# A macaron transformer layer on 8 cores: the transposing DMAs issued by ACT instead of SP

**Trace summary.** One profiled execution on the slowest core, in us unless ns is written; L12 is line 12 of the kernel. 1 busy time (PEld: TensorE's weight loads), 2 busy tenths in 40 slices (PEclk: granted clock), 3 DMA queues, 4 the chain that ended last, 5 costly groups with the idle time before them and its releaser, 6 DMA issues.

```text
span 2995.9 us, 65786 instructions; the slowest of 8 cores (2989.0 to 2995.9 us)
## 1 busy us (share of the span) xinstructions
PE 2937.8 (98%) x24592; PEld 1647.6 (55%) x24874; DVE 1078.4 (36%) x1923; ACT 1403.0 (47%) x1549; POOL 316.7 (11%) x559
## 2 busy tenths in 40 slices
PE   7999999999999999999999999999999999999999
PEld 3458448544464464554654446446455465747556
DVE  4443122554433424424355443342442431313321
ACT  2110110223777777777722377777777772010110
POOL 2112001100011010110110001101011010101000
PEclk9999999999999999999999999999999999999999
DMA  7886658666364364463666736436446355646554
GB/s 249 281 296 219 151 166 241 190 184 207 112 189 154 128 180 149 149 210 102 191 199 199 208 112 188 155 127 172 158 148 203 111 175 188 225 161 222 180 182 163
DMA packets 227874, 541.19 MB, mean 181 GB/s; under 512 B 81200, under 2 KB 130608, under 8 KB 216304
## 3 DMA queue, kind: packets, MB, share of 16 engines
q1 hardware_dynamic: 205888, 461.72, 49.6%
q0 software_dynamic: 21680, 75.25, 7.2%
HBM read 443.56 MB, written 83.89 MB: 176 GB/s over the span
## 4 chain that ended last, share of the span: by engine, by line
PE 91%; DVE 3%; issue 2%; DMA 2%; ACT 2%; SPq 0%; DVEq 0%; ACTq 0%; POOL 0%; POOLq 0%
PE psS L581 21%; PE psF L581 20%; PE psF L620 11%; PE psV L620 11%; PE psV L1353 9%; PE psS L1336 9%; PE psS L1072 7%; PE psV L1087 2%; PE psS L1087 1%; ACT eb L1374 1%; DVE hsb L680 1%; DVE thb L672 0%; DMA bvb<-L_attn_bv 0%; DMA wint<-L_ffn_w_up 0%; PE psF L465 0%
## 5 line engine op out<-in xcount | busy, mean ns | idle before, releaser
L1374 ACT ACTIVATE eb<-psS,cb 128x1024 bf16<-128x1024 f32 x1024 | 1083.5, 1110 | 350.0 <-PE psS L1336 350.0
L1353 PEld LDWEIGHTS psV<-Vs,eb 128*128 128x128 bf16 x8192 | 341.4, 97 | 268.3 <-issue 188.0
L652 ACT ACTIVATE thb<-psS 128x512 f32<-128x512 f32 x192 | 114.6, 597 | 769.4 <-PE psS L581 764.7
L1353 PE MATMUL psV<-Vs,eb 128*128 128x65 bf16 x8192 | 410.0, 194 | 0.0
L581 PE MATMUL psF<-xnf,wus 128*128 128x512 bf16 x1466 | 394.8, 380 | 9.6 <-DVE hsb L680 5.8
L620 PE MATMUL psF<-wds,hsb 128*128 128x256 bf16 x3072 | 393.2, 273 | 0.0
L581 PE MATMUL psF<-xnf,wgs 128*128 128x512 bf16 x1430 | 386.3, 379 | 6.1
L581 PE MATMUL psS<-xnf,wgs 128*128 128x512 bf16 x1503 | 363.1, 382 | 5.9 <-ACT xnf L479 3.0
L581 PE MATMUL psS<-xnf,wus 128*128 128x512 bf16 x1505 | 361.3, 380 | 3.2 <-DVE hsb L680 1.6
L620 PE MATMUL psV<-wds,hsb 128*128 128x256 bf16 x3048 | 337.0, 273 | 0.0
L620 PEld LDWEIGHTS psV<-wds,hsb 128*128 128x128 bf16 x3048 | 297.3, 98 | 35.5
(11 more groups left out here) (104 smaller groups left out, 1789.6 us busy)
## 6 DMA issues: line engine op xcount, KB each, us to landing
wgs<-wgT SPq DMA_DIRECT2D x156, 512.0 KB, 3.7
wus<-wuT SPq DMA_DIRECT2D x156, 512.0 KB, 4.9
wds<-wdT SPq DMA_DIRECT2D x52, 1536.0 KB, 8.9
xb<-L_attn_x SPq DMA_DIRECT2D x32, 512.0 KB, 6.3
rb<-L_attn_x SPq DMA_DIRECT2D x64, 256.0 KB, 5.9
x1s<-rb POOLq DMA_DIRECT2D x64, 256.0 KB, 5.3
xb<-x1s SPq DMA_DIRECT2D x32, 512.0 KB, 6.3
wgs<-w SPq DMA_DIRECT2D x32, 512.0 KB, 6.4
```

The lines of the kernel that those rows point to most:

```text
L652: e.activation(th, gate_bank(u, j), AF.Silu, scale=QS).then_inc(s_gc, 1)
L1353: inst = e.matmul(bank(psV, par)[:, qt * 65:(qt + 1) * 65], eb[:, (i % NE) * 1024 + par * 512 + qt * 128: (i % NE) * 1024 + par * 512 + (q ...
L1374: e.activation(eb[:, (i % NE) * 1024:(i % NE + 1) * 1024], psS[:, (i % 2) * 1024:(i % 2 + 1) * 1024], AF.Exp, bias=cb8[:, hp:hp + 1], scal ...
```

**Starting point.**

| | before |
|---|---|
| time, median of 3 | 2996.56 us (2996.42 to 3352.21) |
| profiled execution, its own time | 2997.47 us |
| its span on the slowest core | 2995.9 us (cores 2989.0 to 2995.9) |
| TensorE (PE) busy | 2937.8 us, 98% |
| ACT busy | 1403.0 us, 47% |
| DVE (VectorE) busy | 1078.4 us, 36% |
| granted TensorE clock | 0.999 on every core |
| chain that ended last | PE 91%, DVE 3%, issue 2%, DMA 2%, ACT 2% |

**Computes.**

```python
x = x + 0.5 * ffn(layernorm(x))      # ffn: silu(x Wg^T) * (x Wu^T), then Wd^T; 3072 hidden, int32 weights / 127
x = x + attn(layernorm(x))           # 16 heads of 64, softmax(q k^T / 8) v
x = x + 0.5 * ffn(layernorm(x))
```

**Change tried.** The two calls of transpose() move from the programs of SP to those of ACT: in F units to the same ticks of "dn", behind whatever ACT does at that tick, and in Q units from k == 4 to k == 7 of the same i, behind the copy that ACT does at k == 6. The waits on s_u, s_v and, in transpose(), on s_xn move along. The load of the next x tile (x_load) stays on SP.

```diff
@@ ffn_act
+            if (what == "dn" and nx is not None and BY_DMA[nx.t0]
+                    and (i, k) in ((1, 8), (3, 10), (3, 16), (5, 12))):
+                if i == 1:
+                    e.wait_ge(s_u, u.j0 + u.nu)
+                transpose(e, nx.t0 + (i - 1) // 2 + (1 if i == 5 or k == 16 else 0))
             yield
@@ ffn_sp
-                if dma and (i, k) in ((1, 8), (3, 10), (3, 16), (5, 12)):
-                    if i == 1:
-                        e.wait_ge(s_u, u.j0 + u.nu)
-                    transpose(e, nx.t0 + (i - 1) // 2 + (1 if i == 5 or k == 16 else 0))
@@ qkv_act
+            if k == 7 and i % 4 == 3 and i < 16 and nx is not None and BY_DMA[nx.t0]:
+                if i == 3:
+                    e.wait_ge(s_v, 32 * s + 8 * g)
+                transpose(e, nx.t0 + (i - 3) // 4)
             yield
@@ qkv_sp
             if nx is not None and k == 4 and i % 4 == 3 and (i - 3) // 4 < 4:
-                if BY_DMA[nx.t0]:
-                    if i == 3:
-                        e.wait_ge(s_v, 32 * s + 8 * g)
-                    transpose(e, nx.t0 + (i - 3) // 4)
                 x_load(e, nx.t0 + (i - 3) // 4 + 4)
```

**After the run.** Slower: a run takes 2.0% more time than it did.

The changed kernel takes 3062.43 us (median of 4 runs, lowest 3046.82) against 2999.32 us for the kernel before in the same comparison: ratio 1.0198, interval 1.0171 to 1.0224, some 59 us slower. Medians here are over all runs, ratios leave out disturbed ones.

What follows compares the result with a forecast made beforehand. TensorE was taken to set the time, busy 2937.8 of 2995.9 us. To 2996.6 us came 3 us for attention, with nothing for SP or the other stretches: 2999.5 us, range 2991 to 3015.

Steps and rivals of the forecast that it cites:

- The cost can only lie where ACT feeds TensorE closely: Two attention stretches, holding 32 of the 60 moved transposes: the only place for a loss, put at 3 us.
- the 28 transposes outside attention are free: Outside attention, ACT has long pauses, so the 28 transposes issued there were counted at no cost.
- ACT hardly waits for its input: In attention, the tile to transpose is normalized before the exponentials of the period in which ACT would issue it.
- a fifth of 16 us: In attention, two transposes in one period lose about 2 us in each of 8 unit changes; 3 us taken.
- SP gives next to nothing back: SP's queue gains up to 89 us of issue time, but mostly waits for TensorE, so next to nothing returns.
- The strongest way to slower: In attention, 32 issues on ACT take 4.75 us each, losing 121 us: 3117 us; slower by over 2% 0.09.
- Within 2%: Whole kernel: time stays within 2% of before, chance 0.89; faster by over 2% was given 0.02.

**Why the prediction was wrong.**

The prediction was 2999.5 us, 2991 to 3015; the changed kernel took 3062.43 us, 1.98% over before (1.71 to 2.24). The main cause is that the transposes left the queue on which the loads run. On a queue of their own they are in flight beside the loads, on the same DMA engines, and both land late. At the end of the second unit on core 0, transposes took 22.9 us to land (8.4 before), weight loads 20.6 (7.5), and the engines moved 179 GB/s (238). TensorE, which had no wait there before, stood 16.5 us behind a residual whose load took 29.0 us to land. With the loads of these stretches put on ACT's queue too, the transposes there landed in 8.1 to 9.7 us on all cores again (13.4 to 23.4 in the changed kernel), and the time up to the first projection fell from 550.3 back to 537.5 us (536.0 before).

Point by point:

- **"The cost can only lie where ACT feeds TensorE closely", and the 28 transposes outside attention are free.** This is the step that failed. It priced a transpose by the time that it takes its issuing engine and put at nothing what it does to the loads in flight beside it, and they to it. On the mean of the cores 41.3 of the 46.1 us lie in the three stretches without attention. With only the attention transposes on ACT, the kernel was 0.26% slower than before. With the change kept whole but the weight loads of the Q units cut from 512 to 32 KB, the two Q stretches returned from 206.4 and 217.9 us to 194.9 and 202.0 (194.3 and 203.0 before). With the parts swapped, transposes on SP and loads on ACT, the kernel was 1.02% slower, and on three of the eight cores the transposes at the end of the second unit landed as late as 17.0 to 20.7 us. So the second queue can cost without ACT issuing a single transpose, though less, and not on every core.
- **ACT hardly waits for its input.** Right: ACT waiting for the same semaphores, with SP issuing, gave a ratio of 0.9995 (0.9982 to 1.0007).
- **In attention one transpose is hidden and two in a period cost about 2 us; a fifth of 16 us was put in for all.** The mechanism was right. The first is issued while the engine computes an exponential; the second, of 2.13 us in the period shown, made the next pair of exponentials late. The size was low: with these transposes alone on ACT the loss was 0.26%, about 8 us on the slowest core and 5.0 us of attention on the mean of the cores, where 3 were forecast.
- **SP gives next to nothing back.** Right as far as the time shows: SP lost all 60 issues, and nothing became faster.
- **The strongest way to slower, an issue of 4.75 us each on ACT.** Not what happened: the median issue on ACT was 1.43 us on core 0, and single ones took up to 14.8, at the end of the second unit, where ACT has nothing else to do. The time came out slower by a way that was not on the list.
- **Within 2%, the outcome held likeliest.** The ratio, 1.98%, lies just inside, its interval reaches to 2.24. That is luck: 41.3 of 46.1 us on the mean of the cores came from stretches that the sum put at nothing.

The time is that of the slowest core, and the late landings strike the cores unevenly: 2989 to 2996 us became 3022 to 3054. On core 0 the 64.2 us are 15.8 us more of busy TensorE and 48.4 us of idle time. The busy part goes with the granted clock, 0.992 in place of 0.999, which was lower where TensorE stood: 0.76 between 490 and 513 us, where TensorE was busy for 7.2 of 23 us, and 1.00 there before the change.

In the Trainium skill, the page DMA: Bandwidth & Descriptors says under "Queues, rings and completion order" that each DMA engine takes turns between the queues that have work, a packet at a time. By that rule, and if what takes a turn is what the profile counts as a packet, a transpose of 248-byte packets would give a turn to a longer load packet (on SP's queue 445.98 MB / 142528 = 3.1 KB on the mean) after each of its own. The slow landings beside full loads and the fast ones beside short loads agree; no run here shows the order of packets itself, nor why the loads, too, slow down. Under "Rules for kernel authors" the page says that spreading DMAs over issuing engines does not add bandwidth and only saves issue time. The trace agrees that nothing is gained, and shows a loss beside it (179 against 238 GB/s at the end of the second unit on core 0).

Open stays why all kinds of transfer slow down when transposes and loads are in flight from two queues, and why some cores are hit harder. A queue of its own also takes a transpose out of its place in the order of the loads, and no run tells the two apart. With all DMAs of the stretches without attention on ACT's queue, transposes landed in 14 us at most, but the Q stretches stayed 7 us long. There TensorE waited 1.4 to 6.6 us, on the six cores that lost most, for a weight load on ACT's queue that ran beside SP's loads for the next unit; that load was not moved alone.

**What to carry to other kernels.**

Moving a DMA to another engine's queue changes what it is in flight with, not only who spends the issue time. For a transfer of many small packets, ask which loads were ahead of it and behind it on the old queue, and look at the landing times where loads are dense, even if the issuing engine has nothing else to do there. A TensorE-bound stretch with hardly a wait in the trace says nothing of how much later its loads may land.

**What the runs showed of the hardware.**

- At the end of the second unit on core 0 a transpose next to loads on the same queue landed in 8.4 us (median of four), next to the same loads on another queue in 22.9, and the loads slowed as much (7.5 to 20.6 us). With the transposes on SP and the loads on ACT it was 20.7 us on core 3, 17.0 and 17.3 on two more cores, and 10.3 to 13.1 on the other five (8.1 to 9.1 before).
- At that place on core 0 the packets of the transposes, 1.05 MB, took 41.1% of the time of the 16 DMA engines on a queue of their own, beside 61.3% for 7.50 MB on SP's queue. On one queue transposes and loads together, 10.62 MB, took 67.8%.
- ACT's queue issues a transpose (1.38 us) while its engine computes exponentials, with no gap between them. The next one (2.13 us), begun at 867.29 us, outlasted the exponentials, which ended at 867.66, and the next pair started late.
- In the changed kernel TensorE had stood for 16.5 us when it went on at 513.6 us. From there to 530.7 us its granted clock was 0.85 of full on the mean, so part of that time lay at 1.2 GHz and the rest at 2.4, and from 530.7 us on it was full. Core 0, 490 to 560 us, in two answers (the columns are the stretch, its length, each engine's busy time and instructions, the clock, the DMA share and GB/s):

```profile
490.00:513.00 23.00, 7.17 (x66) 6.17 (x64) 0.20 (x1) 0.00 (x0) 0.00 (x0) 0.76 1.16 113
```

```profile
513.60:530.70 17.10, 17.06 (x134) 14.27 (x135) 4.69 (x11) 0.00 (x0) 2.90 (x4) 0.85 0.74 267
530.70:560.00 29.30, 29.30 (x262) 25.40 (x260) 5.06 (x8) 0.00 (x0) 3.99 (x6) 1.00 0.22 73
```
